# Loads, layer-norm statistics and angle banks in front of the loop of a routed-attention kernel

### What is the reference?

```python
def _layernorm(x, axis=-1, eps=1e-05):
    m = jnp.mean(x, axis=axis, keepdims=True)
    v = jnp.var(x, axis=axis, keepdims=True)
    return (x - m) / jnp.sqrt(v + eps)

# attention: H = 16 heads, KV = 4, D = 64, K_NODES = 4, TOP_K = 2
q, k, v = x @ wq, x @ wk, x @ wv              # split into heads
logits = x @ wr                               # 4 per head and token
tk_vals, tk_idx = jax.lax.top_k(logits, TOP_K)
tk_w = jax.nn.softmax(tk_vals, axis=-1)
m_i = member.astype(jnp.int32)                # which nodes a token is in
pos = jnp.cumsum(m_i, axis=2) - m_i           # its position inside a node
for n in range(K_NODES):
    c, s = cos_c[pos[..., n]], sin_c[pos[..., n]]
    qr = q * c + _rotate_half(q) * s
    kr = k * c + _rotate_half(k) * s
    probs = softmax(where(causal & member_n, qr @ kr.T * SCALE, NEG))
    outs.append(probs @ v)
y = (tk_w[..., None] * gathered).sum(axis=3) @ wo
# feed-forward
s = x @ Win + bin_
g = einsum(relu(s[..., None] * W1 + b1), W2) + b2
out = x + attention(xn) + (g @ Wout + bout)
```

### What was edited?

The consts, then x of sequences 0 and 1, then the gate and feed-forward input weights, then the other weights are loaded; after them x of the other 30 sequences goes, in three transfers, into buffers that the prologue does not otherwise use (`yT`, `merged`, `exp0`). VectorE takes the statistics of sequences 0 and 1 alone, finishes their moments and normalises sequence 0 before it converts the constants. The statistics of the other 60 tiles are spread behind the four fractions and behind the feed-forward weights, and their moments, with a square root of their own on ScalarE between the sine tables and the first copy of K, stand in front of the first `multiply_q`. The four angle products of sequence 0 go to four banks of PSUM, so that TensorE does not wait between them.

```diff
...
@@ -143,7 +144,8 @@
 
         freq_in = pair_cs[0:PARTS * 2 * NH, :, :, :].rearrange("p r c i -> p (r c i)")[:, 0:2 * NG * 128]
         wk_in = prod_q[:, 0, 0, 0:NKV * D]
-        st = merged[:, 0, 0:B * NB * 6].rearrange("p (t c) -> p t c", c=6)
+        spare = [yT[:, :, :, :].rearrange("p q h n -> p (q h n)"), merged[:, :, :].rearrange("p m j -> p (m j)"),
+                 exp0[:, :, :].rearrange("p r j -> p (r j)")]
 
         def pb(name):
             return ctx.enter_context(nc.psum_tensor(name, [128, 512], fp32))
...
@@ -182,7 +187,9 @@
         pe_waited, dve_waited, pool_waited = sem("pe_waited"), sem("dve_waited"), sem("pool_waited")
         out_mm, outT_made, out_tr, out_read = sem("out_mm"), sem("outT_made"), sem("out_tr"), sem("out_read")
 
-        WEIGHT_LOADS = 7 + 6 * 2
+        GATE_LOADS = 1 + 2 * 2
+        WEIGHT_LOADS = 6 + 4 * 2
+        SPARE_SEQS = (16, 12, B - 2 - 16 - 12)
 
         x_tok = x.rearrange("b (n p) e -> p b n e", p=128)
         out_tok = out.rearrange("b (n p) e -> p b n e", p=128)
@@ -260,25 +267,27 @@
             def prologue():
                 sp.dma_start(cst[:, :], consts[:, 0:C_FREQ]).then_inc(consts_in, 16)
                 sp.dma_start(freq_in, consts[0:PARTS * 2 * NH, C_FREQ:C_COLS]).then_inc(consts_in, 16)
-                stage = cs[:, :, :, :, :].rearrange("p q a b c -> p (q a b c)").rearrange("p (t n e) -> p t n e", t=B, n=NB)
-                for q in range(4):
-                    sp.dma_start(stage[:, 8 * q:8 * q + 8], x_tok[:, 8 * q:8 * q + 8]).then_inc(x_all_in, 16)
+                load_ln(0, 0)
+                load_ln(1, 1)
+                col = lambda v: v.rearrange("(m o) -> m o", o=1)
+                halves = (slice(0, 64), slice(64, 128))
+                sp.dma_start(wr_sb[:, :], wr).then_inc(gate_in, 16)
+                for half, rows in enumerate(halves):
+                    sp.dma_start(win_two[:, half, :], Win).then_inc(gate_in, 16)
+                    sp.dma_start(bin_sb[rows, :], col(bin_)).then_inc(gate_in, 16)
+                sp.dma_start(wk_in, wk).then_inc(weights_in, 16)
                 sp.dma_start(wq_sb[:, :], wq).then_inc(weights_in, 16)
-                sp.dma_start(wk_in, wk).then_inc(weights_in, 16)
                 sp.dma_start(wv_sb[:, :], wv).then_inc(weights_in, 16)
-                sp.dma_start(wr_sb[:, :], wr).then_inc(weights_in, 16)
-                sp.dma_start(wo_sb[:, :, :], wo.rearrange("(h p) e -> p h e", p=128)).then_inc(weights_in, 16)
-                col = lambda v: v.rearrange("(m o) -> m o", o=1)
+                for rows in halves:
+                    for dst, src in ((w1_in, W1), (b1_in, b1), (w2_in, W2), (wout_two, Wout)):
+                        sp.dma_start(dst[rows, :], src).then_inc(weights_in, 16)
                 sp.dma_start(bout_in[:, :], col(bout)).then_inc(weights_in, 16)
                 sp.dma_start(b2_sb[0:64, :], col(b2)).then_inc(weights_in, 16)
-                for half in range(2):
-                    rows = slice(64 * half, 64 * half + 64)
-                    sp.dma_start(win_two[:, half, :], Win).then_inc(weights_in, 16)
-                    for dst, src in ((w1_in, W1), (b1_in, b1), (w2_in, W2), (wout_two, Wout)):
-                        sp.dma_start(dst[rows, :], src).then_inc(weights_in, 16)
-                    sp.dma_start(bin_sb[rows, :], col(bin_)).then_inc(weights_in, 16)
-                load_ln(0, 0)
-                load_ln(1, 1)
+                sp.dma_start(wo_sb[:, :, :], wo.rearrange("(h p) e -> p h e", p=128)).then_inc(weights_in, 16)
+                at = 2
+                for room, seqs, landed in zip(spare, SPARE_SEQS, x_rest_in):
+                    sp.dma_start(room[:, 0:seqs * N].rearrange("p (t n e) -> p t n e", t=seqs, n=NB), x_tok[:, at:at + seqs]).then_inc(landed, 16)
+                    at += seqs
                 sp.dma_start(x_out[:, 0], x_tok[:, 0:1]).then_inc(x_out_in[0], 16)
                 sp.wait_ge(zeroed, 1)
                 replicate(0, 0, 0)
@@ -378,13 +387,14 @@
                                   pos_bf[:, blk].rearrange("p s h -> p (s h)"), ident_bf[:, :], start=True, stop=True)
                 last.then_inc(posT_mm, 1)
 
-            def turn(nb, t):
+            def turn(nb, t, to=p_misc):
 
                 if t == 0:
                     pe.wait_ge(posT_made, nb + 1)
-                wait(pe, frac_made, NG * nb + t)
+                if to is p_misc:
+                    wait(pe, frac_made, NG * nb + t)
                 for s in range(2):
-                    last = mm(p_misc[:, 256 * s:256 * s + 256], freq_bf[:, s, 128 * t:128 * t + 128], posT[:, :], start=True, stop=True)
+                    last = mm(to[:, 256 * s:256 * s + 256], freq_bf[:, s, 128 * t:128 * t + 128], posT[:, :], start=True, stop=True)
                 last.then_inc(turn_mm, 1)
 
             def project_q(b, hp, par):
@@ -482,18 +492,19 @@
 
             def prologue():
                 pe.wait_ge(consts_in, 32)
+                transpose_x(0, 0)
+                pe.wait_ge(gate_in, 16 * GATE_LOADS)
+                logits(0, 0)
                 pe.wait_ge(consts_made, 7)
-                pe.wait_ge(weights_in, 16 * WEIGHT_LOADS)
-                pe.wait_ge(weights_made, 6)
-                mm(p_pt[:, 0:1], wout_two[0:64, :], b2_sb[0:64, :], start=True, stop=True).then_inc(bias_mm, 1)
-                transpose_x(0, 0)
-                logits(0, 0)
                 positions(0, 0)
                 codes(0, 0)
                 transpose_positions(0)
                 for t in range(NG):
-                    turn(0, t)
+                    turn(0, t, score_banks[t])
+                pe.wait_ge(weights_in, 16 * WEIGHT_LOADS)
                 values(0, 0)
+                mm(p_pt[:, 0:1], wout_two[0:64, :], b2_sb[0:64, :], start=True, stop=True).then_inc(bias_mm, 1)
+                pe.wait_ge(weights_made, 6)
                 project_k(0, 0, 0)
                 project_q(0, 0, 0)
                 project_q(0, 1, 0)
@@ -632,6 +643,10 @@
                 wait(act, q_mm, HP * (nb - 1))
                 fn(xnT[:, par], p_misc[:, 0:256], ACT.Copy).then_inc(xnT_made, 1)
 
+            def root(tiles, turn):
+                act.wait_ge(norm_sync, turn)
+                fn(vc[:, tiles], vb[:, tiles], ACT.Sqrt, bias=eps[:, 0:1]).then_inc(std_ready, 1)
+
             def keep_logits(nb, par):
                 act.wait_ge(logits_mm, nb + 1)
                 wait(act, wslot_made, nb)
@@ -663,11 +678,11 @@
                 wait(act, turn_mm, NG * nb)
                 fn(posT[:, :], p_misc[0:PARTS * 2 * NH, 0:256], ACT.Copy).then_inc(posT_made, 1)
 
-            def keep_whole(nb, t):
+            def keep_whole(nb, t, angle=p_misc):
 
                 act.wait_ge(turn_mm, NG * nb + t + 1)
                 wait(act, frac_made, NG * nb + t)
-                fn(whole[:, :], p_misc[:, :], ACT.Copy, bias=ROUND).then_inc(whole_made, 1)
+                fn(whole[:, :], angle[:, :], ACT.Copy, bias=ROUND).then_inc(whole_made, 1)
 
             def absolutes(nb, par, t):
                 act.wait_ge(frac_made, NG * nb + t + 1)
@@ -735,18 +750,18 @@
                 fn(outT[:, :], p_misc[:, 0:256], ACT.Identity, bias=bias_col[:, 0:1]).then_inc(outT_made, 1)
 
             def prologue():
-                act.wait_ge(norm_sync, 1)
-                fn(vc[:, :], vb[:, :], ACT.Sqrt, bias=eps[:, 0:1]).then_inc(std_ready, 1)
+                root(slice(0, 2 * NB), 1)
                 keep_xT(0, 0)
                 keep_logits(0, 0)
                 slot_exps(0)
                 keep_codes(0, 0)
                 keep_positions(0)
                 for t in range(NG):
-                    keep_whole(0, t)
+                    keep_whole(0, t, score_banks[t])
                     absolutes(0, 0, t)
                 keep_values(0, 0)
                 trig(0, 0)
+                root(slice(2 * NB, B * NB), 2)
                 keep_k(0, 0)
                 keep_k(0, 1)
                 keep_xT(1, 1)
@@ -987,13 +1002,13 @@
                                                            AX.X, ALU.add)
                         last.then_inc(pos_made, 1)
 
-            def fractions(nb, par, t):
+            def fractions(nb, par, t, angle=p_misc):
 
                 if t == 0:
                     wait(dve, k_prod, HP * (nb - 1))
                     wait(dve, q_prod, HP * (nb - 1))
                 dve.wait_ge(whole_made, NG * nb + t + 1)
-                stt(cs[:, par, t, 1, :], whole[:, :], -ROUND, p_misc[:, :], ALU.add, ALU.subtract).then_inc(frac_made, 1)
+                stt(cs[:, par, t, 1, :], whole[:, :], -ROUND, angle[:, :], ALU.add, ALU.subtract).then_inc(frac_made, 1)
 
             def multiply_q(b, hp):
 
@@ -1056,7 +1071,56 @@
                 dve.wait_ge(x_out_in[par], loads_of(b, par))
                 tt(x_out[:, par], p_misc[:, 256:512].rearrange("p (n e) -> p n e", n=NB), x_out[:, par], ALU.add).then_inc(out_read, 1)
 
+            def rest_stats(lo, hi):
+
```

(81 more changed lines are left out.)

### What does the profiler show before the change?

One profiled execution on the slowest core, in us unless ns is written; L12 is line 12 of the kernel. 1 busy time (PEld: TensorE's weight loads), 2 busy tenths in 40 slices (PEclk: granted clock), 3 DMA queues, 4 the chain that ended last, 5 costly groups with the idle time before them and its releaser, 6 DMA issues.

```text
span 2548.2 us, 66719 instructions
## 1 busy us (share of the span) xinstructions
PE 2300.0 (90%) x17506; PEld 1451.3 (57%) x17506; DVE 2021.2 (79%) x5446; ACT 2242.0 (88%) x6755; POOL 1749.0 (69%) x1803
## 2 busy tenths in 40 slices
PE   1789899998999989999898999989999898999997
PEld 0456566555565556556555665555556565666555
DVE  4778788887887978788887888878778887888875
ACT  1699899898998989999898998989989898999995
POOL 1667677676776767777676776767767666777773
PEclk9899999999999999999999999999999999999998
DMA  3322222222222222222222222322222222222220
GB/s 108 71 64 63 66 67 58 63 64 62 67 68 53 67 59 67 68 63 57 66 60 68 67 64 51 73 60 67 61 62 60 65 67 67 61 65 60 69 63 16
DMA packets 85058, 162.24 MB, mean 64 GB/s; under 512 B 21457, under 2 KB 47441, under 8 KB 84657
## 3 DMA queue, kind: packets, MB, share of 16 engines
q1 hardware_dynamic: 84656, 157.56, 26.8%
HBM read 14.87 MB, written 4.19 MB: 7 GB/s over the span
## 4 chain that ended last, share of the span: by engine, by line
PE 55%; ACT 18%; issue 12%; DVE 9%; POOL 1%; DVEq 1%; ACTq 0%; POOLq 0%
PE p_sum L430 12%; PE p_alt L430 11%; PE p_pt L458 6%; PE p_pt L447 6%; PE p_qk L398 3%; PE p_misc L473 3%; PE p_qk L399 3%; ACT cs L682 2%; PE p_sum L438 2%; DVE merged L1015 2%; ACT hT L688 2%; PE p_alt L438 2%; ACT cs L681 2%; DVE probs L1052 2%; ACT later L695 2%
## 5 line engine op out<-in xcount | busy, mean ns | idle before, releaser
L1341 POOL TENSOR_SCALAR scaled<-exp,recip,wslot 128x128 f32<-128x128 f32 (+1 forms) x1024 | 505.0, 503 | 676.8 <-DVE recip L1031 676.8
L1323 POOL TENSOR_TENSOR prod_k<-k_sb,pair_cs 128x1024 f32<-128x1024 f32 x256 | 605.6, 2366 | 35.5 <-DMA pair_cs<-cs 35.2
L1023 DVE TENSOR_REDUCE neg_max<-merged 128x4 f32<-128x1024 f32 (+1 forms) x512 | 474.1, 942 | 2.2
L430 PE MATMUL p_sum<-rot 64*128 64x256 f32 (+1 forms) x2048 | 427.6, 497 | 0.0
L430 PE MATMUL p_alt<-rot 64*128 64x512 f32 (+1 forms) x2048 | 415.3, 484 | 0.0
L1004 DVE TENSOR_TENSOR prod_q<-p_qk,pair_cs 128x1024 f32<-128x1024 f32 x256 | 311.9, 1219 | 45.6 <-PE p_qk L399 42.5
L1332 POOL TENSOR_TENSOR rot<-prod_q 128x512 f32<-128x512 f32 x256 | 326.1, 1274 | 23.7 <-DVE prod_q L1004 18.0
L1332 POOL TENSOR_TENSOR rot<-prod_k 128x512 f32<-128x512 f32 x256 | 326.3, 1275 | 18.7
L458 PE MATMUL p_pt<-probsT,v_sb 128*64 128x256 f32 (+1 forms) x2048 | 228.3, 345 | 119.2 <-ACT probsT L719 90.9
L447 PE MATMUL p_pt<-cst,probs 128*128 128x128 f32 x1536 | 269.9, 285 | 42.2 <-DVE probs L1052 28.4
L719 ACT ACTIVATE probsT<-p_pt 128x384 f32<-128x384 f32 x512 | 247.0, 482 | 63.4 <-PE p_pt L447 62.4
(11 more groups left out here) (144 smaller groups left out, 5010.8 us busy)
## 6 DMA issues: line engine op xcount, KB each, us to landing
pair_cs<-cs SPq DMA_DIRECT2D x1024, 128.0 KB, 2.3
code_pair<-code SPq DMA_DIRECT2D x512, 8.0 KB
x_ln<-in_L_attn_x_dram SPq DMA_DIRECT2D x32, 128.0 KB, 2.1
x_out<-in_L_attn_x_dram SPq DMA_DIRECT2D x32, 128.0 KB, 2.1
out_dram<-x_out SPq DMA_DIRECT2D x32, 128.0 KB, 2.2
wq_sb<-in_L_attn_wq_dram SPq DMA_DIRECT2D x1, 512.0 KB, 7.8
wo_sb<-in_L_attn_wo_dram SPq DMA_DIRECT2D x1, 512.0 KB, 5.4
cst<-shape_constants SPq DMA_DIRECT2D x1, 384.0 KB, 3.6
```

Of the source, the lines that this page charges most:

```text
L430: mm(to, q, key, start=(factor is code_pair), stop=False)
L1023: nc.vector.tensor_reduce(neg_max[:, m, to], merged[:, m, cols].rearrange("p (a j) -> p a j", a=4), AX.X, ALU.max, negate=True).then_inc(m ...
L1323: tt(prod_k[:, :, :].rearrange("p c (s i) -> p c s i", s=2), k_sb[:, kv % 2].rearrange("p c (o i) -> p c o i", o=1).broadcast_to([128, 2, ...
L1341: ts(scaled[:, r, cols], exp0[:, r, cols], recip0[:, r, n:n + 1], wslot[:, par, n, g, 0:1], ALU.mult, ALU.mult).then_inc(scaled_made, 1)
```

### What were the times without the change?

| what | us |
|---|---|
| device time, median of 3 runs (2548.55 to 2553.84) | 2552.8 |
| the profiled execution's own time | 2549.95 |
| its span | 2548.2 |
| PE, ACT, DVE, POOL busy | 2300.0, 2242.0, 2021.2, 1749.0 |
| PE busy in slices 1 and 2 of 40 (63.7 us each) | 1 tenth, 7 tenths |
| x to `cs`: first of four issues starts, last ends issuing | 1.83, 13.30 |
| POOL makes the rotated weights, from 29.59 to | 37.11 |
| one fraction of the angles on DVE (L996), from one to the next | 0.69, 2.02 |
| copies and products of the feed-forward weights on DVE, 62.39 to | 64.72 |
| x_ln of two sequences (L224), median from issue to landing | 2.4 |
| first scores (L430) start | 84.22 |

### What happened to the run time?

The edit saved 0.99% of the run time.

| what | before | after |
|---|---|---|
| device time, median of 5 runs, us | 2551.67 (2548.55 to 2553.84) | 2526.42 (2522.44 to 2528.39) |
| the profiled execution's own time | 2549.95 | 2528.39 |
| its span | 2548.2 | 2526.6 |
| xn of sequence 0 starts (L914, now L929) | 41.64 | 9.80 |
| first copy of K starts (L724, now L739) | 70.53 | 43.88 |

The ratio is 0.9901, 95% interval 0.9886 to 0.9915: 25 us faster, by 22 to 29. The medians differ by 25.25 us, the first scores by 25.66 us and the first outT by 25.4 us, so the gain is whole when the bodies of the sequences begin. The spans of the two profiled executions differ by 21.6 us only: in them the bodies take 3.8 us of it back.

The account below looks back on a forecast made before the run. Until the first scores at 84.22 us the kernel was taken as one dependent chain. Terms of -30.3 + 0.3 + 7 = -23 us took 2552.8 to 2530 us, range 2520 to 2538.

Parts of the forecast that it names:

- The prologue is one chain: Up to the first scores at 84.22 us: one dependent chain, so what is saved there moves the end by as much.
- Head: From the start to xn of sequence 0: two sequences' x and four statistics suffice, xn near 11.3, 30.3 us earlier.
- Until the first fraction the chain is unchanged: From xn to the first fraction of the angles: no change, put at nothing in the sum.
- Angles: Sequence 0's four angle products: four banks bring nothing, six statistics behind each fraction overfill VectorE's idle time, +0.3 us in all.
- Given back: After the fourth fraction: deferred statistics and moments hold the second root and the copy of K until 47.1, 7 us lost.
- The bodies are untouched: In the sequences' bodies behind the prologue: nothing changes, so the end moves by what the prologue saves.
- the way to slower that the prediction named: In the bodies: running out of step, 1 us more for each of 32 sequences, gives 2562 us; slower by over 0.2%: 0.03.

### Why was the prediction right, and which of its terms were off?

The main cause of the 25 us: the first sequence's normalised x no longer waits for all of x and for 64 statistics. It starts at 9.80 us instead of 41.64, 31.84 us earlier, and 6.2 us of that are given back before the first scores, which start 25.66 us earlier. The medians moved by 25.25 us. With all statistics put back in front of it the kernel took 2544.01 us.

**The prologue is one chain, and the bodies pass its gain on.** The prediction took what is saved ahead of the first scores as what the end moves by. Right to within a few us. The first scores moved by 25.66 us, the outT of the first sequence by 25.4. That the medians moved by so nearly the same is partly luck: the spans of the profiled executions differ by 21.6 us, and the kernel before, 2551.67 us here, took 2548.77 and 2549.18 us in two longer series of runs.

**Head: xn 30.3 us earlier.** 31.84 us measured. x of two sequences was in at 6.16, not near 7, and the moments on four columns took 2.68 us, not 3.3. Both halves of the change are needed. With all statistics put back in front and the new order of the loads kept, xn started at 41.55 and the first scores at 83.84, 0.4 us ahead of before, which is what the four banks give. With the other 30 sequences loaded ahead of the first two and the split kept, xn started at 25.28, the first scores at 73.1, and the kernel took 2540.41 us, 8.4 us under the kernel before on that chip. One thing is not explained: the kernel with all statistics in front still took 4.8 us less than the kernel before on the same chip (2544.01 for 2548.77), and these us are in the bodies, not at the first scores.

**Until the first fraction the chain is unchanged.** Nearly: from xn to the first fraction it grew from 14.08 to 14.48 us. 0.28 of it is one product of the routing on VectorE, which took 0.58 us instead of 0.29 (at 17.91) beside GpSimd's rotation of the weights, which in the kernel before was over when the routing began.

**Angles: four banks bring nothing, the six statistics cost 0.3 us.** Both terms were off. Four banks did bring 0.15 us a step, and the statistics cost nothing but a wait for data. The step that failed is the reading of the rounding that starts 0.04 us behind the end of the absolute value, at 57.11 in the kernel before: the two were taken as back to back on ScalarE. The rounding was waiting for its angles, which TensorE had at 57.08 (start, duration and the wait before it):

```profile
56.47 0.61 PE L387 MATMUL p_misc<-posT,freq_bf 96*128 96x256 bf16 x2 [1.41 <-DVE cs L996]
```

With the angles there it starts 0.54 us after the absolute value's start, not 0.67, while that one is still ending, and the period is 1.87 us instead of 2.02. With one bank put back the steps were 2.00 and 2.02. With four banks and no statistics between the fractions, all of them being in front of xn, it is 1.87 too, and VectorE idles 1.18 us in each; six statistics took 1.25 us, not 1.43. What did cost was the landing of 2 MB: the first statistic of the rest waited 0.94 us, and the second fraction behind it. From the first fraction to the fourth it is 6.53 us instead of 6.06, +0.5 for the +0.3 forecast.

**Given back: 7 us in front of the first product of Q.** The prediction had the copy of K wait for the second root, and that one for the other statistics and the first half of their moments. 5.3 us measured: 4.3 up to the copy of K (13.07 us from the fourth fraction, 8.75 before) and 1.0 behind it. The place was right. With the second moments and root moved behind the norm of sequence 1, the copy of K started at 39.17 instead of 43.88 and the product of Q at 42.04 instead of 47.73, and from the fourth fraction to the copy of K it was 8.81 us, as good as before. The size was off by 2.7 us at the copy of K, for the most part because a statistic was priced at 0.24 us from the old loop; the 24 of `merged` took 4.72 us, 0.197 each, so 36 took 7.0 us and not 8.6. Another 0.8 us are the prediction's own adding up: counted from a fourth fraction near 31.7, which has the 0.3 us of the angles in it, its terms give the root near 46.5 and not 47, and those 0.3 us stand in the sum once more. The term of 1.0 us behind the copy was not foreseen: a 128x60 product of the moments took 2.32 us instead of 0.22, beside GpSimd's prod_k (44.54 to 46.88), and kept the product of Q back.

**Sum.** Forecast -30.3 + 0.3 + 7 = -23 us, 2530; measured -31.84 + 0.40 + 0.47 + 4.32 + 0.98 + 0.01 = -25.66 us at the first scores, and 2526.42 us. The misses of head and give-back have the same sign, as cheaper small work helps both, and are 3.2 us together; 0.4 us up to the first fraction, put at nothing, and 0.2 us of the angles stand against them. So the forecast was right in its mechanism and in its main term, and 2.7 us short.

**The bodies are untouched.** Their instructions are unchanged, their time is not quite. In the profiled executions the changed kernel's bodies take 3.8 us more from the first outT to the last (2333.3 for 2329.5): every second sequence takes 74.5 us instead of 74.2 to 74.3, and one of the others 81.3 us instead of some 79.3. Two more instructions on ScalarE ahead of the bodies are not what does it: with a second square root added to the kernel before, the short sequences stayed at 74.2 to 74.3 us. What does it stays open; 0.25 us in each of 14 sequences are 3 to 4 us, less than the 6 us between the runs of one kernel.

The time lies well inside the forecast range, and the way to slower that the prediction named (1 us more for each sequence) did not come: the lasting effect on the bodies is 0.25 us in every second sequence.

### What carries over to other kernels?

- Ahead of a long pipeline only what its first item needs is worth waiting for. Cut both the load and the work on it to that item: at the first scores, the order of the loads without the split of the work gave nothing of the 26 us beyond the 0.4 of the four banks, the split without the order 11.
- Work that is put off has to be placed by its reader as well. The moments of the other sequences stood in front of the first product of Q, though nothing read them until sequence 2, and 5 us went back; moved on once more they kept the routing of sequence 1 waiting, and 3 of the 5.7 us that this won at the first scores went again.
- Price the deferred work from its own form. Sixty statistics with fixed addresses are not 60 turns of the old loop, and an operation beside another engine's may take ten times as long (2.32 us for 0.22).
- Two operations that touch in a timeline need not be bound to each other. Look what the second one's input did: here TensorE's product ended 0.03 us before the rounding began.

### What did the runs show of the hardware?

**A loop with addresses in registers.** In the kernel before, eight statistics in the loop took 1.91 us with 0.22 us idle behind them, 0.27 us each; unrolled, with fixed addresses, eight took 1.64 us and 24 took 4.72 us, 0.197 each. How much of it is the loop and how much the addresses is not separated.

**VectorE beside GpSimd.** The product rstd*rstd on 128x60 takes 0.22 us when GpSimd is idle (at 55.43 with the moments moved behind the norm of sequence 1) and 2.32 us when it starts 0.1 us behind GpSimd's prod_k, ending 0.08 us behind it (46.96 and 46.88). Both read their operands from SBUF. The Trainium skill, page "SBUF — State Buffer", section "SBUF: two separate sides", calls the port pair that the two engines share an exclusive lock, held for the whole instruction, the other one blocked, also when VectorE has two inputs in SBUF and GpSimd reads SBUF. Beside prod_k the trace agrees: 2.32 us, to the end of GpSimd's operation. With the moments moved behind the norm of sequence 1 another product of the moments met the next prod_k:

```profile
50.96 2.35 POOL L1356 TENSOR_TENSOR prod_k<-k_sb,pair_cs 128x1024 f32<-128x1024 f32 x1 [0.17 <-POOL rot L1365]
51.12 2.26 DVE L1099 TENSOR_TENSOR va<-va 128x60 f32<-128x60 f32 x1
```

Not every GpSimd operation holds VectorE to its end. In the changed kernel with its four angle products in one bank, a product of two inputs in SBUF took 0.71 us instead of 0.29 beside GpSimd's rotation of the weights, ended 0.73 us before it, and the next product of the same form took 0.28 us beside it:

```profile
17.50 1.49 POOL L1381 TENSOR_SCALAR wq_rot<-wq_sb 128x512 f32<-128x512 f32 x1 [13.26 <-DMA wo_sb<-in_L_attn_wo_dram]
17.55 0.71 DVE L979 TENSOR_TENSOR sel<-slot,lg 128x128 f32<-128x128 f32 x1
18.18 0.28 DVE L980 TENSOR_TENSOR sel<-slot,lg 128x128 f32<-128x128 f32 x1
```

There the measurement does not fit "the whole instruction", as far as the profile's spans of GpSimd, which are rough, can tell. Such waits stand on the chain in both kernels: the two operations that normalise sequence 1 take 2.94 us together beside GpSimd's prod_k and rot (52.40 in the changed kernel), those of sequence 0 0.60 us.

**A change of ScalarE's table.** Each load of a table took 1.28 us, also the one that the second root brought. The Trainium skill, page "ScalarE: Activation LUTs", section "What ACT_TABLE_LOAD costs", gives 1283 ns for the load, which the trace bears out, and a drain of 1380 ns beside it. No such drain is in the trace here: in the changed kernel the load starts at 39.73, 1.48 us after the start of a table's sine that takes 1.47 us. In the kernel before with a second root added, the root starts 0.02 us behind the end of the load, and the copy of K behind it comes 1.65 us later, the 1.28 of the load and the 0.35 of the root. So 1.28 us is the price here.

**TensorE's granted clock and sequences of different length.** Sequences that begin at a jump of the hardware loop take 78, 79 or 81 us in one and the same kernel. Three such sequences of the kernel with x of the other 30 sequences loaded first, as windows (stretch, length, busy time of PE, PEld, DVE, ACT and POOL with instructions, granted clock, DMA share, GB/s):

```profile
278.20:356.10 77.90, 70.51 (x551) 44.72 (x549) 62.07 (x168) 70.11 (x212) 54.35 (x57) 1.00 0.27 63
430.60:509.80 79.20, 72.14 (x551) 45.57 (x549) 62.11 (x168) 70.17 (x213) 54.43 (x57) 0.98 0.27 62
584.30:665.40 81.10, 73.73 (x551) 46.47 (x549) 62.27 (x168) 70.10 (x213) 54.36 (x57) 0.96 0.26 60
```

The work is the same, the mean granted clock is 1.00, 0.98 and 0.96 of full speed (2.4 GHz), and the length goes with it; of the engines only TensorE is busy for longer. Read in stretches of 6 us, TensorE is busy for only 3.8 to 4.1 us of the one with the jump in all three. In that stretch and the next the clock stays at 1.00 in the first sequence, is 0.85 and 0.87 in the second and 0.84 and 0.88 in the third, where two stretches later it falls once more, to 0.74. Why it falls in two of them and not in the first, after the same work, these rows do not show. One dip goes with 1.3 us, the second with 1.9, and a run has 13 such sequences. That would be enough for the 6 us between the runs of one kernel; that it is what makes them is not shown.
